# Moving the second biases' term of a top-2 expert layer into the middle of the expert loop

**Trace summary.** How to read it: one execution, slowest core, us unless ns; L and a number is a source line. 1 busy time by engine, 2 the same in 40 slices (tenths; PEclk the granted TensorE clock), 3 DMA queues, 4 the chain that set the end, 5 groups by cost and what they waited for, 6 DMA issues and landing times.

```text
span 1190.9 us, 27797 instructions
## 1 busy us (share of the span) xinstructions
PE 1091.9 (92%) x10120; PEld 833.6 (70%) x10120; DVE 838.0 (70%) x2333; ACT 807.9 (68%) x1868; POOL 413.8 (35%) x405
## 2 busy tenths in 40 slices
PE   5999999999999999999999998898898888888876
PEld 3887878887888878788676666576566556556645
DVE  6665656565656556564623657999999999999964
ACT  3666666666667676761424353899999989999933
POOL 1885654545455556512200213335100100100043
PEclk9999999999999999999979997999999999999989
DMA  5222222322323222213100023011310202200001
GB/s 150 61 60 67 62 58 72 75 61 72 79 72 79 72 70 67 59 46 89 39 1 1 1 72 80 1 41 41 81 42 6 46 9 39 43 6 4 3 6 36
DMA packets 29176, 58.67 MB, mean 49 GB/s; under 512 B 4298, under 2 KB 12514, under 8 KB 29042
## 3 DMA queue, kind: packets, MB, share of 16 engines
q1 hardware_dynamic: 29042, 56.90, 19.4%
HBM read 25.29 MB, written 5.37 MB: 26 GB/s over the span
## 4 chain that ended last, share of the span: by engine, by line
PE 63%; DVE 11%; issue 11%; ACT 9%; POOL 4%; DMA 1%; SPq 0%; ACTq 0%; POOLq 0%; DVEq 0%
PE pT L1367 15%; PE pO L1275 14%; PE pS L1313 11%; DVE Zb L1048 5%; PE pS L1431 4%; PE pT L1450 4%; ACT probs L823 4%; PE pT L1226 4%; ACT PT L802 3%; PE pS L1402 2%; DVE Sm L1063 2%; PE pT L1230 2%; PE pS L1545 1%; POOL Kl L608 1%; PE pT L1538 1%
## 5 line engine op out<-in xcount | busy, mean ns | idle before, releaser
L1367 PE MATMUL pT<-cst,probs 128*128 128x128 f32 x2304 | 361.0, 284 | 49.0 <-ACT probs L823 40.6
L1367 PEld LDWEIGHTS pT<-cst,probs 128*128 128x128 f32 x2304 | 254.5, 141 | 136.8 <-ACT probs L823 94.4
L823 ACT ACTIVATE probs<-probs,nmax 128x128 f32<-128x128 f32 (+7 forms) x256 | 198.6, 776 | 130.8 <-DVE nmax L1058 129.9
L802 ACT COPY PT<-pT 128x512 f32<-128x512 f32 (+3 forms) x576 | 262.7, 480 | 19.7 <-PE pT L1367 17.8
L1058 DVE CUSTOM_DVE_ANT_0 probs<-pS,causal_wide 128x128 f32<-128x128 f32 (+7 forms) x256 | 192.1, 750 | 91.8 <-PE pS L1313 84.2
L1275 PE MATMUL pO<-PT,V 128*64 128x128 f32 (+1 forms) x4608 | 230.1, 277 | 3.7 <-DVE attnT L1028 1.1
L823 ACT ACTIVATE probs<-Sm,nmax 128x128 f32<-128x128 f32 (+7 forms) x256 | 199.9, 781 | 42.0 <-DVE nmax L1063 34.5
L1275 PEld LDWEIGHTS pO<-PT,V 128*64 128x64 f32 (+1 forms) x4608 | 180.3, 113 | 40.3 <-issue 32.7
L1048 DVE TENSOR_SCALAR Zb<-pS 128x128 bf16<-128x128 f32 (+7 forms) x256 | 192.3, 751 | 11.1 <-PE pS L1319 9.8
L1063 DVE CUSTOM_DVE_ANT_0 Sm<-pS,Zb 128x128 f32<-128x128 f32 (+7 forms) x256 | 193.4, 755 | 6.7
L1091 DVE COPY PT<-pT 128x256 f32<-128x256 f32 (+3 forms) x192 | 99.9, 520 | 115.7 <-PE pT L1367 114.3
(11 more groups left out here) (195 smaller groups left out, 1374.5 us busy)
## 6 DMA issues: line engine op xcount, KB each, us to landing
wq_t<-factors SPq DMA_DIRECT2D x32, 256.0 KB, 4.0
Qs<-Ql SPq DMA_DIRECT2D x30, 256.0 KB, 3.7
Kh<-Kh SPq DMA_DIRECT2D x30, 256.0 KB, 3.6
Kl<-Kl SPq DMA_DIRECT2D x30, 256.0 KB, 4.6
QS<-split_q SPq DMA_DIRECT2D x24, 192.0 KB
KS<-split_k SPq DMA_DIRECT2D x24, 192.0 KB
split_k<-parts SPq DMA_DIRECT2D x10, 256.0 KB, 2.9
w0s<-in_w SPq DMA_DIRECT2D x8, 192.0 KB, 4.0
```

Of the source, the lines that this page charges most:

```text
L802: nc.scalar.copy(PT[:, g % 2, h, k0 * P:(k0 + nk) * P], pT[r % TBANKS][:, 0:nk * P])\
L823: nc.scalar.activation(probs[:, i % NPROB, 0:n], src[:, 0:n], ACT.Exp, bias=nmax[:, i % 4:i % 4 + 1], scale=-1.0, accum_out=total).then_in ...
L1367: m = nc.tensor.transpose(pT[r % TBANKS][:, kt * P:(kt + 1) * P], probs[:, item % NPROB, (k0 + kt) * P:(k0 + kt + 1) * P], ident)
```

**Old kernel.**

| what | value |
|---|---|
| median of three runs | 1187.57 us (1187.09 to 1190.93) |
| the profiled execution | 1192.74 us, span 1190.9 us |
| TensorE (PE) busy | 1091.9 us, 92% of the span |
| VectorE (DVE) busy | 838.0 us, 70% |
| ScalarE (ACT) busy | 807.9 us, 68% |
| mean granted clock of TensorE | 0.975 of full |

**Reference program.**

```python
# x: 2048 tokens x 128; E = 8 experts, K = 2 of them for each token, F = 256
probs = softmax(x @ router_w + router_b)
topk_p, topk_i = top_k(probs, 2);  topk_p = topk_p / topk_p.sum(-1)
rank = position of the assignment among those of its expert
keep = rank < cap
h = gelu(x @ w1[e] + b1[e])
eo = h @ w2[e] + b2[e]
out[token] = sum over its two experts e of keep * topk_p * eo
```

**Change tried.** Ranks are counted behind the fourth up-projections, into another bank (7 for 5). The transposes, copies and matmuls of the biases' term are done for one batch at a time, at steps 6 and 12 of the loop: transposes ahead of the down-projection of that step, matmuls behind it, in banks 2 and 3. VectorE adds the product to `acc` behind the sums of the step, and the first sum of each batch is a multiplication with no addend.

```diff
@@ -55,6 +55,7 @@
 NMASK = 3
 EPS = 1e-5
 MASKED = -1e30
+BIAS_AT = (6, 12)
 
 F32R = mybir.dt.float32r
 PARTS = 3
@@ -877,10 +878,12 @@
                 for u in range(per_batch):
                     gelu(m, u)
 
+            def weights_turned(b):
+                for j in range(NB // B * b, NB // B * (b + 1)):
+                    act.wait_ge(wgT_done, j + 1)
+                    nc.scalar.copy(wgT[:, j * BANK:(j + 1) * BANK], bank[2 + j % 2][0:E, :]).then_inc(wgT_ready, 1)
+
             gelus(2)
-            for j in range(NB):
-                act.wait_ge(wgT_done, j + 1)
-                nc.scalar.copy(wgT[:, j * BANK:(j + 1) * BANK], bank[4 + j][0:E, :]).then_inc(wgT_ready, 1)
             for m in range(AHEAD, B * E):
                 if m == E + AHEAD + 3:
                     part(0, 0)
@@ -991,7 +996,7 @@
 
                 if what == "ym":
                     last = j // 2 * E + E - 1
-                    dve.wait_ge(added, NT + last * ST + (j % 2 + 1) * TPB)
+                    dve.wait_ge(added, last * ST + (j % 2 + 1) * TPB)
                     moments(2, 0, j, tile)
                 elif what == "yn":
                     norm(2, 0, j, tile, lambda n: yn2[:, j % 2, n % TPB, :], yn_ready[2])
@@ -1160,27 +1165,34 @@
                                     ALU.mult).then_inc(r_, 1)
             dve.wait_ge(rank_done, 1)
 
-            nc.vector.tensor_scalar(keep, bank[5][:, 0:NT * E].rearrange("p (n e) -> p n e", n=NT),
+            nc.vector.tensor_scalar(keep, bank[7][:, 0:NT * E].rearrange("p (n e) -> p n e", n=NT),
                                     float(CAP), None, ALU.is_lt).then_inc(r_, 1)
             dve.wait_ge(r_, 13)
             nc.vector.tensor_tensor(wgt, wgt, keep, ALU.mult).then_inc(wgt_ready, 1)
             dve.wait_ge(wgt_ready, 1)
 
-            for j in range(NB):
-                dve.wait_ge(b2_done, j + 1)
-                nc.vector.tensor_copy(acc[:, j * TPB:(j + 1) * TPB, :], bank[4 + j].rearrange("p (n d) -> p n d", n=TPB))\
-                    .then_inc(added, TPB)
-
             def sums(m, banks):
 
 
                 for j in banks:
                     dve.wait_ge(down_done, m * 2 + j + 1)
-                    dve.wait_ge(added, NT + ((m - 1) * ST + (j + 1) * TPB if m % E else 0))
+                    if m % E:
+                        dve.wait_ge(added, (m - 1) * ST + (j + 1) * TPB)
+                    if m - 1 in BIAS_AT:
+                        dve.wait_ge(b2_added, BIAS_AT.index(m - 1) * (NB // B) + j + 1)
                     for t in range(TPB):
                         n = m // E * ST + j * TPB + t
-                        nc.vector.scalar_tensor_tensor(acc[:, n, :], bank[down_bank(m, j)][:, t * P:(t + 1) * P],
-                                                       wgt[:, n, m % E:m % E + 1], acc[:, n, :], ALU.mult, ALU.add).then_inc(added, 1)
+                        part, weight = bank[down_bank(m, j)][:, t * P:(t + 1) * P], wgt[:, n, m % E:m % E + 1]
+                        if m % E:
+                            nc.vector.scalar_tensor_tensor(acc[:, n, :], part, weight, acc[:, n, :], ALU.mult, ALU.add).then_inc(added, 1)
+                        else:
+                            nc.vector.tensor_scalar(acc[:, n, :], part, weight, None, ALU.mult).then_inc(added, 1)
+                if m in BIAS_AT:
+                    for j in range(NB // B):
+                        to = acc[:, m // E * ST + j * TPB:m // E * ST + (j + 1) * TPB, :]
+                        dve.wait_ge(b2_done, BIAS_AT.index(m) * (NB // B) + j + 1)
+                        dve.wait_ge(added, m * ST + (j + 1) * TPB)
+                        nc.vector.tensor_tensor(to, bank[2 + j].rearrange("p (n d) -> p n d", n=TPB), to, ALU.add).then_inc(b2_added, 1)
 
             for m in range(E):
                 sums(m, (0, 1))
@@ -1443,7 +1455,10 @@
                 for j in range(2):
                     last = m - 2 if m <= E else m - 1
                     pe.wait_ge(h_ready, m * per_batch + FC0 * (j + 1))
-                    pe.wait_ge(added, NT + (last * ST + (j + 1) * TPB if last >= 0 else 0))
+                    if last >= 0:
+                        pe.wait_ge(added, last * ST + (j + 1) * TPB)
+                    if m == 1:
+                        pe.wait_ge(r_, 13)
                     for t in range(TPB):
                         for f in range(FC0):
                             n = j * TPB + t
```

More of the change, by code:

```diff
@@ L365, in build @@
         wgT_done, wgT_ready = sem("wgT_done"), sem("wgT_ready")
-        b2_done = sem("b2_done")
+        b2_done, b2_added = sem("b2_done"), sem("b2_added")
         up_done, h_ready, down_done, added = sem("up_done"), sem("h_ready"), sem("down_done"), sem("added")
@@ L895, in _ @@
                 gelus(m)
+                if m - AHEAD in BIAS_AT:
+                    weights_turned(BIAS_AT.index(m - AHEAD))
                 if m == E + AHEAD + 2:
@@ L1473, in _ @@
                              start=False, stop=True, skip_group_check=True).then_inc(lg_done, 1)
-            up(2)
[L1476 to L1494, removed]
+            def rank():
+                pe.wait_ge(r_, 8)
+                nc.tensor.matmul(bank[7][:, 0:NT * E], upperb[:, :], selb[:, :, :], start=True, stop=False, skip_group_check=True)
+                for n in range(1, NT):
+                    m = nc.tensor.matmul(bank[7][:, n * E:NT * E], onesb[:, :], selb[:, 0:NT - n, :],
+                                         start=False, stop=(n == NT - 1), skip_group_check=True)
+                m.then_inc(rank_done, 1)
@@ new lines, in turn_weights, with biases @@
+            def turn_weights(b):
+                pe.wait_ge(h_ready, E * per_batch)
+                if b > 0:
+                    pe.wait_ge(proj1_copied, 10)
+                pe.wait_ge(wgt_ready, 1)
+                for n in range(b * ST, (b + 1) * ST):
+                    m = nc.tensor.transpose(bank[2 + n // TPB % 2][0:E, (n % TPB) * P:(n % TPB + 1) * P], wgt[:, n, :], ident)
+                    if n % TPB == TPB - 1:
+                        m.then_inc(wgT_done, 1)
+            def biases(b):
+                for n in range(b * ST, (b + 1) * ST):
+                    if n % TPB == 0:
+                        pe.wait_ge(wgT_ready, n // TPB + 1)
+                    m = nc.tensor.matmul(bank[2 + n // TPB % 2][:, (n % TPB) * P:(n % TPB + 1) * P], wgT[:, n * P:(n + 1) * P],
+                                         b2s[:, :], start=True, stop=True)
+                    if n % TPB == TPB - 1:
+                        m.then_inc(b2_done, 1)
@@ L1497, in _ @@
                     up(m + AHEAD)
+                if m == 0:
+                    rank()
+                if m in BIAS_AT:
+                    turn_weights(BIAS_AT.index(m))
                 if m == E + 2:
@@ L1502, in _ @@
                 down(m)
+                if m in BIAS_AT:
+                    biases(BIAS_AT.index(m))
                 if m == E + 2:
                     pe.wait_ge(xnT_ready[2], 2)
-                    pe.wait_ge(added, NT + E * ST)
+                    pe.wait_ge(added, E * ST)
                     for u, (j, which) in enumerate(PROJECTIONS):
```

**Forecast.** The prediction took TensorE's serial, low-clock piece around the router as the limit: 16.0 us earlier first down less 5.35 us bias work in the loop saves 10.6 us, 1187.57 to 1177.0 us, range 1173.0 to 1182.0.

**After the run.** Faster: a run takes 0.78% less time than it did.

| | kernel before | changed kernel |
|---|---|---|
| median, first comparison, 6 runs each | 1190.17 us (1187.09 to 1193.17) | 1181.28 us (1179.14 to 1183.77) |
| median, second comparison, 6 and 4 runs | 1192.62 us (1186.87 to 1196.16) | 1178.87 us (1178.78 to 1181.33) |
| span of the first profiled execution | 1190.9 us | 1179.9 us |

The ratio is 0.9922 (95% interval 0.9905 to 0.9939) in the first comparison and 0.9896 (0.9866 to 0.9927) in the second: 0.8 to 1.0% faster, about 9 to 12 us. Both traced executions of the kernel before (1192.74 and 1192.96 us) took longer than its medians, so traces set the two kernels further apart than the medians do.

What follows compares the result with a forecast made beforehand.

Steps and rivals of the forecast that it cites:

- The fourth ups follow at 592.78 and cover the selection; the first down comes 16.0 us earlier: At the router: fourth up-projections directly behind the third, 3.44 us, then ranks, 1.11 us; first down at about 597.4, not 613.42.
- The bias work costs half of its half-clock time, 5.35 us, in the loop: Behind the downs of steps 6 and 12: turning and biases, 10.69 us before, cost 2.7 us at each place at full clock.
- What comes later moves as a whole: After the experts' last four downs: everything later shifts as a whole, with no further term in the sum.
- The reason that the prediction implies for the fall of the clock, TensorE's idle gap: At the router: TensorE idles 2.42 and 0.71 us, clock 0.50; with the gap covered, work there was priced at full clock.
- The rival that the clock falls there in any case, at 1184.5 us: At the router: clock falls whether or not TensorE idles; about 15 us at half clock cost some 7.5 us; no own chance.
- The way to end slower, further falls started by the bias work inside the loop: Router fall stays, loop work sets off another, half behind step 12 costs 2.7 us more: 1194.7 us; chance of slower 0.02.

**Why the prediction was right, and where a step of it was off.**

Forecast were 1177.0 us from a base of 1187.57, 10.6 us saved; measured were 8.9 us (1190.17 to 1181.28, ratio 0.9922) and, on another occasion, a ratio of 0.9896. Both the direction and the size of the saving hold. The absolute time came out 4.3 us above the forecast, near the upper end of its range; 2.6 us of that is the base, a median of three runs that six runs put at 1190.17.

**Main cause.** TensorE no longer spends 17 us at half clock around the router. In the kernel before, it waited 2.42 us for VectorE's selection and 0.71 us for the weights, then ran the small matmuls of the bias work (weights of 8 columns, then of 8 rows), worth 5.7 us at full clock, at half clock (10.69 us), and carried that clock into the fourth up-projections (5.71 us for 3.44). In the changed kernel the granted clock is 1.00 from 593 to 620 us, in both of its traces. The first down starts 16.7 us earlier (18.5 less the 1.7 us of another low stretch ahead of the changed code). Its parts: half of 17.1 us at low clock, 8.5 us; 3.1 us of idle time; 5.7 us of bias work moved away. They add to 17.3; about 1.1 us of the idle time fell into the low stretch, where a low clock costs nothing, so half of that, 0.55 us, is counted too often, which leaves 16.8. The bias work comes back in the loop for 6.1 us, so its move as such gains nothing: the profit is the clock, about 8 us, and the idle time, about 3.

**"The fourth ups follow at 592.78 and cover the selection; the first down comes 16.0 us earlier": right.** It came 16.7 us earlier. (By its own terms, 592.78 + 3.44 + 1.11 = 597.33, the step is 16.1.) The small remainder is the ranks, taken at 1.11 us from a row that was at half clock already; at full clock they took 0.54 us.

**"The bias work costs half of its half-clock time, 5.35 us, in the loop": right in kind, too low in size.** Two times 0.87 us of turning and 1.98 us of biases is 5.70 us, and the neighbours lengthened too: the ups behind the first batch of biases took 3.82 us for 3.62. With the biases' term left out the loop was 4.5 us shorter; 6.1 us, once a low stretch at its end, which the changed kernel's traces do not have, is taken off. The whole kernel gained 6.3 us by the changed kernel's first comparison and 3.2 by its second, so the times bear the 6.1 out only roughly. Halving a half-clock time was too hopeful by 0.35 us for matmuls this small, whose time did not double: 16 bias records took 1.98 us at full clock and 3.56 at half.

**"What comes later moves as a whole": missed.** It can be the largest miss of the sum, 0.6 or 2.9 us by the pair of traces. From the second attention's first scores to the end the changed kernel took 464.9 and 464.5 us, the kernel before 462.0 and 463.9. In both pairs about 1.6 to 2 us of it lie in the last 60 us: from the last output projection to the end 57.3 and 57.7 us, against 55.7 twice. The code is the same; the granted clock is lower there, 0.77 and 0.78 over 30 us against 0.89. This is no chance of one trace: it is 55.7 us in the three kernels with a part of the change or with filled gaps, too, and 59.7 us in the one with the biases' term left out. Against it stands the fall ahead of the router, also in untouched code, which worked for the change by 1.7 us. The two nearly cancel, which the prediction owes to luck and not to insight.

**The reason that the prediction implies for the fall of the clock, TensorE's idle gap, was half of the truth.** Filling both gaps with useless matmuls and moving nothing left a fall behind the bias matmuls, 6.9 us long, and gained 2.6 us (ratio 0.9978), not the 8 that the idle gap as sole cause would bring. Putting the gap back into the changed kernel (ranks ahead of the fourth ups) gave a low stretch of 3.4 us and cost 4.1 us at the first down (4 to 7 us of the whole time), not 10. Keeping only the bias work in front, behind the fourth ups, gave 3.4 us too, with a gain of 6.8 us; there two short waits remained, 0.71 us ahead of the small matmuls and 0.94 us behind them. So either cause, nearly alone, makes a short fall, and together they make one of 17 us. Each half of the change already takes away most of that low stretch, 13.7 of 17.1 us. Whether their gains add up, 6.8 and 5.2 us against 9.3 or 12.4 us of the whole, the times leave open.

The rival that the clock falls there in any case, at 1184.5 us, is refuted by the windows of the changed kernel: 1.00 in both traces. The way to end slower, further falls started by the bias work inside the loop, did not occur in the changed kernel: the same small matmuls ran at full clock at steps 6 and 12, with downs and ups around them. Where the ranks stood ahead of the fourth ups, though, the second half met a low stretch that had begun ahead of it, and its turning took 1.45 us for 0.87.

The Trainium skill, "TensorE: Matmul & The Clock Gate", Part 1, describes a clock with two levels, 1.2 and 2.4 GHz, set by how busy the array has been recently. The traces agree that the lower level is half of the upper (windows at 0.50 and at 1.00). The same page, in "Why this matters for your kernels", advises to leave no long idle gaps between bursts of matmuls. Here that advice was not enough: with TensorE busy for 7.80 of 8 us the clock still went down behind the small matmuls. That page's Part 1 also says that the hardware's observation runs freely, so that the same kernel is caught differently from run to run. The two traces of the kernel before agree for the end of the experts, 15.43 against 14.29 us for the same 128 records; at the router they do not differ, 17.1 us at half clock in both.

**What stays open.** Why the fall at 574 to 583 us stood in both traces of the kernel before and in none of the six others, though the code ahead of it is the same in all, and why the changed kernel's tail is slower. Both are low-clock stretches in code that nobody touched; no run isolated their cause. Why the two causes at the router make a stretch so much longer together than either does is not shown either. And the quickest executions of the kernel before, near 1187 us, were not traced: their mean granted clock is 0.978 to 0.980, that of the traced ones 0.975 and 0.972, so it is not shown that they hold the whole 17.1 us.

**What to carry to other kernels.**

When a serial piece shows a granted clock of 0.5, price it twice: its wait, and everything in and behind it that runs at half clock; here the clock was three quarters of the profit. Fill the wait with large matmuls that are needed anyway, and put small ones between dense work rather than in a row of their own. Moving work from one place on the limiting engine to another gains nothing by itself: its price comes back in full (here 5.7 us taken away, 6.1 us returned by the traces), unless the old place cost extra.

**What the runs showed of the hardware.**

- The granted clock fell with no idle gap above 0.2 us ahead of it: behind some 5 us of small matmuls (weights of 8 columns or 8 rows), with TensorE busy 7.80 of 8 us, it was low for 6.9 us.
- Low stretches are not of one length: 3.4 us behind a gap of 2.4 us alone, 3.4 to 6.9 us behind the small matmuls with at most 0.94 us idle beside them, 17.1 us (in both traces) behind the two together. In the last, TensorE was busy for 8.00 of 8 us at 0.50.
- A gap of the same kind does not always bring a fall: behind the 2.3 us wait at the end of the experts the clock fell in one trace of the kernel before and not in the other, a difference of 1.7 us in the same kernel. It fell there in three of all eight traces. Behind the 2.4 us wait ahead of the ranks it fell in all three traces that have it.
- A transpose or matmul with weights of 8 columns or rows costs no less than a full one: 8 turning records took 0.87 us and 16 bias records 1.98 us, where 16 records of the down-projection with 128 rows took 1.78 us.
